# Strassen's scheme for the second feed-forward product, with GpSimd summing the exponents

## The edit

- A chunk's second product (1024 x 1024 by 1024 x 1024) becomes one level of Strassen's scheme in Winograd's form: seven products of 512-sized quarters, 28 groups of four matmuls with one addition to `y` each. Groups four apart continue in the same PSUM bank, so partial sums chain there. Both products, and the projection of the queries, share one ring of four banks; the scores have one pair of banks instead of two pairs.
- VectorE forms the sums of quarters of `h` in each chunk (`hidden_sums`). It forms those of the weights in the first pass (`weight_sums`); they are stored in DRAM and loaded in the later passes.
- Keys and values go to DRAM and are loaded for each pair of heads into two buffers.
- GpSimd sums the exponents. The denominators are formed in the scores' banks, for a chunk's last job at the start of the next chunk.
- The layer norm of later tiles moves from the second product to the first, its reciprocal root from ScalarE to an integer estimate on VectorE with three Newton steps on GpSimd (`roots`). The first product in chunk 0 goes through all hidden blocks before the second half of the tokens.

```diff
+SLOT1 = [1, 4, 7, 10, 13, 16, 19, 22]
+SLOT2 = [1, 2, 4, 5, 7, 8, 10, 11, 13, 14, 16, 17, 20, 22, 23, 25]
+LAST = {1: 25, 2: 27}
+DEN0 = 19
+VISIT = {0: {}, 1: {s: k for k, s in enumerate(SLOT1)}, 2: {s: k for k, s in enumerate(SLOT2)}}
+P1, P2, P3, P4, P5, P6, P7 = range(7)
+ORDER = [(P1, 0), (P1, 1), (P2, 0), (P2, 1), (P6, 0), (P6, 1), (P7, 0), (P7, 1),
+         (P5, 0), (P5, 1), (P4, 0), (P4, 1), (P3, 0), (P3, 1)]
+OPENS = (P1, P2, P7)
+WSLOT = {P1: 0, P2: 1, P3: 2, P5: 3, P6: 4, P7: 5, P4: 6}
+DEST = {P1: (0, 0), P2: (0, 0), P6: (1, 0), P7: (1, 1), P5: (1, 1), P4: (1, 0), P3: (0, 1)}
+def position(n):
+    step, (prod, side) = n // 14, ORDER[n % 14]
+    return prod, 2 * step + side
...
+        pF = [ps(f"pF{i}", [128, 512], F32) for i in range(4)]
+        LHS = {P1: A11, P2: A12, P3: S4, P4: A22, P5: S1, P6: S2, P7: A21}
...
             # GpSimd
+            def roots(T):
+                v = 15 * (T // 2 - 4) + 3
+                yy = rstd[:, :, 1:2]
+                for it in range(3):
+                    e.wait_ge(s_nr, v)
+                    e.tensor_tensor(out=nt[:, :, :], in0=vv[:, :, :], in1=yy, op=ALU.mult).then_inc(s_nr, 1)
...
+            def sums(n, kc):
+                e.wait_ge(s_ex, 8 * n + kc + 1)
+                if kc == 1:
+                    if n > 0:
+                        e.wait_ge(s_sp, 2 * n)
+                    e.tensor_tensor(out=acc[:, :], in0=X[:, 0, :], in1=X[:, 1, :],
+                                    op=ALU.add).then_inc(s_sum, 1)
+                else:
+                    e.wait_ge(s_sum, 7 * n + kc - 1)
+                    e.tensor_tensor(out=acc[:, :], in0=acc[:, :], in1=X[:, kc % 2, :],
+                                    op=ALU.add).then_inc(s_sum, 1)
...
             # TensorE
-                    for u in range(8):
-                        mm = e.matmul(B[r % 2], h[:, u, t * 128:(t + 1) * 128], W2[:, dh, u, :],
-                                      start=(u == 0), stop=(u == 7))
+                    for k in range(4):
+                        mm = e.matmul(F[r % 4], LHS[prod][:, k, t * 128:(t + 1) * 128], W2[:, j, k, :],
+                                      start=(k == 0 and prod in OPENS),
+                                      stop=(k == 3),
+                                      skip_group_check=prod not in OPENS)
                     mm.then_inc(s_l2, 1)
+                    if pend and s == 0:
+                        denominators(JB[gc] - 1, 8 * JB[gc])
+                    if nj == 2 and s == DEN0:
+                        denominators(JB[gc], 8 * JB[gc] + 12)
+                    if s in VISIT[nj]:
+                        k = VISIT[nj][s]
+                        if k > 0:
+                            values(k - 1)
+                        scores(k)
+                    if nj and s == LAST[nj]:
+                        values(8 * nj - 1)
...
+                def scores(k):
+                    n, kc = JB[gc] + k // 8, k % 8
+                        if pend:
+                            e.wait_ge(s_rb, 2 * JB[gc] - 1)
...
+                    if m > 0:
+                        e.wait_ge(s_ex, m)
+                    e.matmul(pS[:, 0:512], kp[g % 2][0:64, ks],
+                             q[0:64, n % 2, :], start=True, stop=True)
...
             # ScalarE
+                def inverse(n):
+                    e.wait_ge(s_den, n + 1)
+                    e.activation(out=RB, in_=pS[:, 0:512], func=AF.Ln).then_inc(s_rb, 1)
+                    e.wait_ge(s_rb, 2 * n + 1)
+                    e.activation(out=RB, in_=RB, func=AF.Exp, scale=-1.0).then_inc(s_rb, 1)
+                if pend:
+                    inverse(JB[gc] - 1)
...
+                    if m >= 2:
+                        n2, kc2 = (m - 2) // 8, (m - 2) % 8
+                        e.wait_ge(s_av, m - 1)
+                        e.wait_ge(s_sum, 7 * n2 + max(kc2, 1))
+                    e.activation(out=X[:, k % 2, :], in_=pS[:, :], func=AF.Exp,
+                                 scale=SCALE_ATT).then_inc(s_ex, 1)
...
             # VectorE
+            def hidden_sums(gc, no, k0, k1):
+                e.wait_ge(s_h, 16 * gc + group_no(gc, 3 + k1, 1) + 1)
+                ks, v = slice(k0, k1), 12 * gc + 4 * no
+                e.tensor_tensor(out=S1[:, ks, :], in0=A21[:, ks, :], in1=A22[:, ks, :],
+                                op=ALU.add).then_inc(s_s, 1)
...
+                hidden_sums(gc, 0, 0, 2)
+                hidden_sums(gc, 1, 2, 3)
+                hidden_sums(gc, 2, 3, 4)
+                for s in range(28):
+                    e.wait_ge(s_l2, 28 * gc + s + 1)
+                    yt = y[:, dh, t + 4 * mh, :]
+                    e.tensor_tensor(out=yt, in0=F[RP[gc, s] % 4],
+                                    in1=b2bc[:, dh, :] if c == 0 and prod in FIRST else yt,
+                                    op=ALU.add).then_inc(s_y, 1)
+                    if pend and s == 3:
+                        job_out(JB[gc] - 1)
```

More of the change, by code:

```diff
@@ L60, in ring_table @@
             rg[g, i] = len(user)
[L61 to L71, removed]
+            user.append(("h", 16 * g + i + 1))
+        for n in range(JB[g], JB[g + 1]):
+            rq[n] = len(user)
+            user.append(("q", n + 1))
+        for n in range(28):
+            rp[g, n] = len(user)
+            user.append(("y", 28 * g + n + 1))
+    return rg, rq, rp, user
+RG, RQ, RP, RUSER = ring_table()
 LNB = {1: 8, 2: 12, 17: 16, 18: 20, 33: 24, 34: 28}
 XT_NEED = [8, 16, 24, 32]
+CONV0 = {0: (0, 3), 1: (3, 6)}
 def build_program():
@@ new lines, in x_load, with t_store @@
+            def x_load(T):
+                if T >= 10:
+                    e.wait_ge(s_ap, T - 1)
+                if T % 8 < 2 and T >= 16:
+                    for s in range(4):
+                        e.wait_ge(s_st[s], 16 * 4 * (T // 8 - 1))
+                e.dma_start(out=xtw[T % 2],
+                            in_=d_x[T * 128:(T + 1) * 128, :]).then_inc(s_x[T % 2], 16)
+            def t_store(gc, j):
+                e.wait_ge(s_t, 4 * gc + [1, 3, 2, 4][j])
+                e.dma_start(out=w2s[gc, j].rearrange("p (a b) -> p a b", b=512),
+                            in_=Wb[3 + j]).then_inc(s_ts[j], 16)
@@ new lines, in t_load, with pair_load @@
+            def t_load(gc, prod):
+                j = WSLOT[prod] - 3
+                e.wait_ge(s_ts[j], 16 * NCHK)
+                e.wait_ge(s_l2, 28 * (gc - 1) + FREED[prod])
+                e.dma_start(out=Wb[3 + j], in_=w2s[gc % NCHK, j].rearrange("p (a b) -> p a b", b=512)
+                            ).then_inc(s_w2[3 + j], 16)
+            def pair_load(g):
+                p, pr = g // 8, g % 8
+                if pr < 2:
+                    if p % 2 == 0:
+                        for i in range(8):
+                            e.wait_ge(s_kd[i], 16 * 4 * (p // 2 + 1))
+                    else:
+                        e.wait_ge(s_o, 16 * p)
+                if g >= 2:
+                    e.wait_ge(s_sc, 8 * (2 * g - 2))
+                    e.wait_ge(s_av, 8 * (2 * g - 2))
+                e.dma_start(out=kp[g % 2], in_=kD[p // 2, pr]).then_inc(s_kp[g % 2], 16)
+                e.dma_start(out=vpp[g % 2], in_=vD[p // 2, pr]).then_inc(s_vp[g % 2], 16)
@@ L263, in _ @@
             for gc in range(NGC):
                 p, c = gc // NCHK, gc % NCHK
+                b, half = p // 2, p % 2
                 if gc in LNB:
[L266 to L273, removed]
+                    if gc == 1:
+                        x_load(8)
+                        x_load(9)
+                    x_load(LNB[gc] + 2)
+                    x_load(LNB[gc] + 3)
@@ L274, in _ @@
+                if c == 0 and p > 0:
+                    for k in range(4, 16):
+                        final((p - 1) * 16 + k)
+                        if k < 12:
+                            xr_load((p - 1) * 16 + k + 4)
+                for n in range(JB[gc], JB[gc + 1]):
+                    if n % 2 == 0:
+                        pair_load(n // 2)
+                if p == 0:
+                    for j in (0, 2, 1, 3):
+                        t_store(gc, j)
                 if c == 14:
-                    e.wait_ge(s_ap, [16, 24, 32, 32][p])
@@ L276, in _ @@
                     for f in range(p * 16, p * 16 + 4):
                         xr_load(f)
-                if c == 15:
[L279 to L282, removed]
+                for s in range(28):
+                    if half == 0 and c in (2, 3) and s in KVSLOT:
+                        kv_store(b, c - 2, KVSLOT[s])
+                    if c == 15 and s in (19, 22, 25):
+                        k = {19: 0, 22: 1, 25: 2}[s]
+                        final(p * 16 + k)
+                        xr_load(p * 16 + k + 4)
+                    if NCHK <= gc + 1 < NGC:
+                        for prod in (P6, P7, P5, P4):
+                            if s + 1 == FREED[prod]:
+                                t_load(gc + 1, prod)
@@ L283, in _ @@
+                if c == 15:
```

(178 more changed lines are left out.)

618 lines of the change are left out of this document (277 added, 341 removed).

## What the kernel has to compute

```python
xn = layernorm(x)                            # [16, 2048, 1024]
xd = conv1d(xn, width 3, stride 2, padding 1, one filter a channel) + conv_b   # 1024 tokens
q, k, v = linear_q(xn), linear_k(xd), linear_v(xd)     # 16 heads of 64
s = softmax(q @ k.T / 8) @ v                 # in each head
s = linear_out(s)
logits = rms(xn @ gate_w.T + gate_b) * rms_w           # 8 experts
top = max(softmax(logits / 0.5));  norm_g = top / (top + 1e-6)
h = gelu(xn @ w1[e] + b1[e])                 # every expert e: 1024 -> 2048
y = h @ w2[e] + b2[e]                        # 2048 -> 1024
g = silu(sum over e of y * norm_g)
return x + s * g
```

## Baseline

| | before |
|---|---|
| time, median of 3 runs | 4487.22 us (4477.48 to 4548.97) |
| span of the profiled execution, slowest core | 4479.8 us |
| spans of the 8 cores, and clock granted to TensorE | 4457.8 to 4479.8 us, 0.993 to 0.995 |
| TensorE (PE) busy | 4290.0 us, 96% |
| VectorE (DVE) busy | 1660.2 us, 37% |
| ScalarE (ACT) busy | 1586.9 us, 35% |
| GpSimd (POOL) busy | 447.5 us, 10%, nearly all of it issuing loads |
| DMA | 352.7 MB, mean 79 GB/s |

### Its profile

The page is one execution under the profiler, slowest core; times in us unless marked ns, Lnnn a source line. Parts: engine busy times, 40 slices in busy tenths (PEclk is TensorE's granted clock), DMA queues, the critical chain, the costliest instruction groups (busy, mean ns, idle before and its releaser), DMA issues.

```text
span 4479.8 us, 59801 instructions; the slowest of 8 cores (4457.8 to 4479.8 us)
## 1 busy us (share of the span) xinstructions
PE 4290.0 (96%) x20754; PEld 1825.0 (41%) x20754; DVE 1660.2 (37%) x2200; ACT 1586.9 (35%) x2053; POOL 447.5 (10%) x851
## 2 busy tenths in 40 slices
PE   6999999999999999999989999999999999999998
PEld 2444343444444444444434443344443444444443
DVE  4243534323434333323442434433325333323334
ACT  2223444333333433333312244443333433333332
POOL 1111010011010010011010101010010110011000
PEclk9999999999999999999999999999999999999999
DMA  7544343445544444444484434343355444444433
GB/s 147 97 85 64 57 71 62 64 69 80 130 90 78 67 73 65 67 69 69 85 155 83 85 60 69 62 69 66 60 84 129 69 71 67 66 69 73 67 65 94
DMA packets 146477, 352.70 MB, mean 79 GB/s; under 512 B 17416, under 2 KB 17544, under 8 KB 144656
## 3 DMA queue, kind: packets, MB, share of 16 engines
q0 software_dynamic: 121856, 297.92, 42.2%
q1 hardware_dynamic: 24336, 50.97, 3.7%
HBM read 629.90 MB, written 16.78 MB: 144 GB/s over the span
## 4 chain that ended last, share of the span: by engine, by line
PE 79%; issue 6%; DVE 5%; DMA 4%; ACT 4%; SPq 1%; DVEq 0%; ACTq 0%; POOLq 0%
PE pA L464 36%; PE pB L569 31%; DMA out<-xt 3%; PE pA L501 3%; PE pV L533 2%; PE pS L517 2%; ACT L657 2%; DVE acc L839 1%; PE pA L517 1%; DVE y L893 1%; ACT h L657 1%; PE pB L551 1%; DVE hl L846 1%; DMA obc<-ob 1%; PE pS L434 1%
## 5 line engine op out<-in xcount | busy, mean ns | idle before, releaser
L569 PE MATMUL pB<-W,h 128*128 128x512 bf16 x8192 | 1860.5, 380 | 14.3 <-DVE y L889 13.4
L464 PE MATMUL pA<-xn,W 128*128 128x512 bf16 x8192 | 1807.0, 379 | 49.6 <-ACT h L657 48.9
L893 DVE TENSOR_TENSOR y<-pB,y 128x512 f32<-128x512 f32 x960 | 657.7, 688 | 2277.8 <-PE pB L569 2277.4
L569 PEld LDWEIGHTS pB<-W,h 128*128 128x128 bf16 x8192 | 771.6, 98 | 1050.1 <-issue 185.7
L464 PEld LDWEIGHTS pA<-xn,W 128*128 128x128 bf16 x8192 | 779.5, 98 | 1004.7 <-issue 86.4
L657 ACT ACTIVATE h<-pA,b1s 128x512 bf16<-128x512 f32 x1024 | 697.2, 687 | 1177.2 <-PE pA L464 1176.5
L839 DVE TENSOR_TENSOR acc<-acc,X 128x1024 f32<-128x1024 f32 x384 | 468.6, 1220 | 19.9
L289 POOL DMA_DIRECT2D W<-w x512 | 270.2, 529 | 1627.9 <-PE pA L464 1609.2
L688 ACT ACTIVATE X<-pS 128x1024 bf16<-128x1024 f32 x256 | 261.7, 1022 | 450.7 <-PE pS L519 368.4
L295 POOL DMA_DIRECT2D W<-w x256 | 135.4, 535 | 2189.9 <-PE pB L569 2189.0
L688 ACT ACTIVATE X<-pA 128x1024 bf16<-128x1024 f32 x256 | 260.4, 1017 | 0.0
(11 more groups left out here) (110 smaller groups left out, 1587.2 us busy)
## 6 DMA issues: line engine op xcount, KB each, us to landing
W<-w POOLq DMA_DIRECT2D x512, 256.0 KB, 4.2
W<-w POOLq DMA_DIRECT2D x256, 512.0 KB, 7.3
xt<-x SPq DMA_DIRECT2D x64, 256.0 KB, 3.5
out<-xt SPq DMA_DIRECT2D x64, 256.0 KB, 3.8
xt<-x SPq DMA_DIRECT2D x24, 512.0 KB, 4.1
qws<-qw POOLq DMA_DIRECT2D x32, 256.0 KB, 4.4
ows<-ow POOLq DMA_DIRECT2D x7, 1024.0 KB, 10.9
y<-x SPq DMA_DIRECT2D x8, 512.0 KB, 13.7
```

Source lines behind the costliest of these rows:

```text
L464: mm = e.matmul(A[i % 2], W1[:, u, cc, :], xn[half][:, cc, ts * 512:(ts + 1) * 512], start=(cc == 0), stop=(cc == 7))
L569: mm = e.matmul(B[r % 2], h[:, u, t * 128:(t + 1) * 128], W2[:, dh, u, :], start=(u == 0), stop=(u == 7))
L893: e.tensor_tensor(out=y[:, dh, t, :], in0=B[RG[gc, i] % 2], in1=y[:, dh, t, :], op=ALU.add).then_inc(s_y, 1)
```

## On the chip

Change in run time: +1.5%.

The changed kernel takes 4556.09 us (median of 4 runs, 4553.89 to 4564.18). Its ratio to the kernel before is 1.0152, with a 95% interval of 1.0116 to 1.0188: slower by 1.5%, where 4340 us and faster was forecast.

A forecast was written before the change was run, and what follows sets the result against it. The prediction took TensorE, busy for 96% of the span, to bound the kernel. Its terms summed as 4487 - 313 + 50 + 60 + 56 = 4340 us, with a range of 4235 to 4500.

The forecast's parts named there:

- The matmuls saved: Second product: 1024 of 8192 matmuls go, all on TensorE's path, 0.227 us each, so 232 us leave it.
- The additions to `y`: Second product: VectorE makes 1792 evictions of 0.69 us instead of 1024; 28 take 19.3 us within 25.4 us, mostly hidden.
- the first product's wait for the GELU: First product: with four banks its wait for the GELU, 48.9 us, should nearly vanish.
- the denominators' wait for a bank: Attention's denominators: their wait for a free bank, 31.9 us, should nearly vanish.
- The logarithm: Chunks after one with a job: first scores wait for table load (1.28 us) and logarithm (0.60 us), half covered; 50 us.
- The sums on GpSimd: Exponent sums on GpSimd: 1.22 to 3.66 us each, 2.44 in the middle; hidden in single-job chunks, not in two-job ones.
- the 60 us: The 12 two-job chunks: two GpSimd sums per three groups take 4.9 us against some 4 us of matmuls, costing 60 us.
- The strongest way to the other side: GpSimd sums of 3.66 us or more: about 4 us in 40 chunks, 18 in 12; some 4600 us (slower: chance 0.17).
- The layer norm: Layer norm's root through twelve small GpSimd steps: should keep a wait like the 34.6 us before the change.
- a lump of 56 us: Twice as many group changes, convolutions ahead of evictions and a longer end: together 56 us added.

## Review

### Why the prediction was wrong

**The main cause.** The saving is real, but three waits on TensorE that are new or have grown, and the clock that falls behind them, cost more than it brings: for exponents (101.9 us, 3.1 before), most of all at the change of jobs in a two-job chunk; of the scores for a logarithm (71.3 us, none before); and of the transposes for normalised tiles (111.8 us, 52.0 before). With a second buffer for the sums of exponents, the denominators in a bank of their own and the layer norm asked for later, and Strassen's scheme, the sums on GpSimd and the keys and values in DRAM left as they are, the kernel took 4354.24 us, 2.8% less than the kernel before (ratio 0.9716, 0.9687 to 0.9746), where the change itself took 1.5% more. Each of the three edits alone gave 69, 78 and 62 us (62, 70 and 53 by the ratios to the kernel before).

**The matmuls saved: right, if a little large.** The forecast took 1024 x 0.227 = 232 us off the path. Between visits of attention, 16 matmuls of the second product took 3.55 us before (802.80 to 806.35) and 12 took 2.70 us after (854.11 to 856.81): 0.222 and 0.225 us each, so groups of four run nearly as fast as groups of eight, and 8192 x 0.222 - 7168 x 0.225 makes some 205 us. Counted over the whole traces, from each matmul's start to the next one's with the waits left out, the second product took 1822.7 us before, 1651.1 after, and 1625.9 with the three edits. The additions to `y`, 1792 instead of 1024, hid as forecast (21.8 us of waits against some 14 before), the first product's wait for the GELU fell from 48.9 to 9.9 us, and the denominators' wait for a bank, 31.9 us, is gone.

**The logarithm: right in kind, too small.** The forecast let the scores wait, in each chunk after one with a job, for a table load and a logarithm that one group of matmuls half covers: 50 us. The trace shows 71.3 us over 48 chunks, 1.5 us each where some 1.0 was forecast, and moving the denominators to a bank of their own gave 78 us.

**The sums on GpSimd: the wrong mechanism.** The forecast bounded the price of a sum (1.22 to 3.66 us, 2.44 in the middle) and put 60 us on the pace of two-job chunks, where sums would come faster than GpSimd makes them. The price was 2.13 us, and it did not matter: with the sums back on VectorE at 1.2 us, and the first job's sums split earlier, the kernel measured 1.0003 of the kernel before (0.9982 to 1.0025), and with the sums on GpSimd and a second buffer 1.0013 (1.0002 to 1.0024). What cost was the order: one buffer for the sums, released by a split that stands behind a later addition in VectorE's stream, so that GpSimd, ScalarE and TensorE waited in turn, 4.69 us in each of 12 chunks, with the clock at half behind it. The second buffer alone gave 69 us, so the 60 us came near by luck. Other waits for exponents, some 5 us in each two-job chunk and 59 to 64 us in all, stayed whichever engine summed, and no term stood for them. The strongest way to the other side, sums of 3.66 us, did not come to pass; the kernel became slower without it. (Its terms, 4 us in 40 chunks and 18 us in 12 in place of the 60 us, make 4656 us and not "some 4600".)

**The layer norm: the step that failed most openly.** The forecast left its wait "like today's 34.6 us" though the work moved from the second product to the first. It became 105.2 us. (Both figures are TensorE's waits at one of two pairs of banks; with the other, and without the kernel's start, where both kernels wait 23 to 24 us, the six normalising chunks went from 29 to 88 us.) Tiles that land late, statistics, twelve GpSimd steps of 0.2 us (4.2 us with the waits between them) and the scaling stand in one line, and TensorE asked after five groups. In one such chunk it stood 11.4 us and then 6.7 us. Loading the tiles earlier and asking later brought the 105.2 us to 22.3, and gave 62 us.

**Three terms that the sum did not have, or had only in a lump.** The first is the clock: the mean granted clock fell from 0.993 to 0.974, 87 us by the mean, some 50 of them on work, as TensorE ran on at 1.2 GHz behind waits such as the 4.69 us. The second is the load of keys and values from DRAM, which TensorE awaits for 26.2 us in two chunks. The third is attention in twice as many visits; the forecast had only a lump of 56 us, without a working, for more changes of group, moved convolutions and a longer end. These are the visits in a single-job chunk, first before, then after (start, us, engine, line). A visit has four matmuls of values and four of scores before, two and two after; one line of each kind is shown, and the product's next group:

```profile
806.35 0.40 PE L533 MATMUL pV<-X,vp 128*64 128x512 bf16 x1
...
806.91 0.39 PE L517 MATMUL pS<-q,kf 64*128 64x512 bf16 x1
...
807.45 3.63 PE L569 MATMUL pB<-W,h 128*128 128x512 bf16 x16
```

```profile
853.45 0.40 PE L694 MATMUL pV<-X,kvb 128*64 128x512 bf16 x1
...
853.79 0.39 PE L679 MATMUL pS<-q,kvb 64*128 64x512 bf16 x1
...
854.11 1.04 PE L730 MATMUL pF<-W,hs 128*128 128x512 bf16 x4
```

Four visits of 1.10 us a job became eight of 0.66 us: 0.9 us more in each of 64 jobs, some 56 us by this one pair of visits. Counted over the traces as above, the matmuls of scores and values took 285.5 us before and 339.9 with the three edits, 54 us more. A pair of half-array matmuls starts 0.22 to 0.24 us after one of its own shape and 0.32 to 0.34 us after one of another, and the change doubles the changes of shape. The Trainium skill's page "TensorEngine Tiling (Array Packing)", section "Key Properties", says that a change of tiling mode drains TensorE; this trace agrees in that each change costs about 0.1 us.

**The balance.** TensorE stands 180.0 us more (369.8 against 189.8) and is busy 97.2 us less (4192.8 against 4290.0): that is the 82.8 us by which the profiled spans differ. Of the 97.2 us, counted as above, the second product gives 172 back, scores and values take 62, and 12 or so go to the other matmuls; the lowered clock is within these figures. What keeps the kernel with all three edits from more is in part still open: its two-job second product takes 43.26 us against 39.41 before, with TensorE waiting 68.8 us for exponents in all, and 21.7 us go on keys and values; no run took either away.

### What to carry to other kernels

When matmuls are taken from a kernel whose matrix engine is 96% busy, first list every wait that the new order of work lays on that engine, with the instruction that ends it: a buffer handed from engine to engine and back is released where the releasing instruction stands in its engine's stream, not when its data is ready. A job moved to a slower idle engine is judged by who waits for its last result, since here 2.1 us instead of 1.2 us a sum cost nothing that could be measured, and one release in the wrong place cost 69 us. Price each new wait with the half clock behind it, but count the clock on work alone: what the mean loses within a wait is in the wait already. And look at the chunks by kind: here the second product of 40 chunks won 1.5 us each, while that of 12 chunks lost some 11 and the first product of a chunk that normalises tiles 25.

### What the runs showed of the hardware

Small operations of VectorE with two SBUF operands stand still here while GpSimd sums. Two of the gate's, 64 elements wide, took 0.22 us before; these are the same two after, and the sums of GpSimd beside them:

```profile
3335.27 1.89 DVE L1113 TENSOR_TENSOR gl<-gl,gr 128x64 f32<-128x64 f32 x1
...
3341.98 1.91 DVE L1128 TENSOR_TENSOR gl<-gl,gr 128x64 f32<-128x64 f32 x1
```

```profile
3334.95 2.12 POOL L454 TENSOR_TENSOR acc<-acc,X 128x1024 f32<-128x1024 f32 x1 [1.13 <-ACT X L842]
...
3341.68 2.12 POOL L454 TENSOR_TENSOR acc<-acc,X 128x1024 f32<-128x1024 f32 x1 [0.68 <-ACT X L842]
```

Each starts 0.3 us into a sum and ends 0.1 us after it; with the sums on VectorE the same two took 0.22 us. A third of the kind, begun 0.03 us ahead of a sum (at 3338.28), took 0.21 us. The additions to `y`, with one operand in PSUM, kept their 0.69 us beside the same sums. The Trainium skill's page "SBUF — State Buffer", section "SBUF: two separate sides", says that such an operation and one of GpSimd that reads SBUF share a pair of ports, held for a whole instruction; the trace agrees. Here it touches eight instructions, and TensorE has no wait within 6 us of any of them.
